# Reciprocal roots by ScalarE's logarithm and exponential with one Newton step, and table loads of four numbers, in a convolution and mixture-of-experts block

**Profile.** The page is one execution under the profiler, slowest core; times in us unless marked ns, Lnnn a source line. Parts: engine busy times, 40 slices in busy tenths (PEclk is TensorE's granted clock), DMA queues, the critical chain, the costliest instruction groups (busy, mean ns, idle before and its releaser), DMA issues.

```text
span 391.4 us, 9513 instructions
## 1 busy us (share of the span) xinstructions
PE 303.8 (78%) x3068; PEld 283.8 (73%) x3068; DVE 296.2 (76%) x490; ACT 217.4 (56%) x530; POOL 221.1 (56%) x234
## 2 busy tenths in 40 slices
PE   2939998497959696309996789999999699992371
PEld 1819997486958695208995779999999699992251
DVE  0199699699589996996886749898898748982392
ACT  1985084574434557544774657777777557772000
POOL 8000000777677388777777777777777746664000
PEclk9975589879578658857999989999999879998555
DMA  8960000111111035225112333333434222101997
GB/s 257 364 191 3 0 2 0 49 55 49 49 55 49 27 88 146 69 68 151 52 55 68 110 104 111 101 90 104 110 91 121 82 73 77 50 28 29 361 379 218
DMA packets 39127, 40.01 MB, mean 102 GB/s; under 512 B 6112, under 2 KB 32098, under 8 KB 39088
## 3 DMA queue, kind: packets, MB, share of 16 engines
q1 hardware_dynamic: 28624, 21.77, 19.5%
q0 software_dynamic: 7232, 13.10, 10.0%
q10 hardware_dynamic: 3232, 4.59, 3.7%
HBM read 22.08 MB, written 18.27 MB: 103 GB/s over the span
## 4 chain that ended last, share of the span: by engine, by line
PE 48%; DVE 22%; issue 11%; ACT 6%; DMA 5%; POOL 4%; SPq 2%; POOLq 0%; ACTq 0%; DVEq 0%
PE ps L542 11%; PE ps L620 5%; DVE pr L744 5%; PE ps L634 5%; PE ps L621 5%; PE ps L633 5%; PE ps L635 5%; PE ps L622 5%; POOL expert_rows L357 4%; DMA w2hi<-expert_rows 3%; PE ps L609 3%; ACT junk L398 3%; DVE xh L787 2%; SPq L306 2%; DMA convw<-in_L_ffn_Wr 1%
## 5 line engine op out<-in xcount | busy, mean ns | idle before, releaser
L331 POOL DMA_INDIRECT slot_rows<-rows,idx x98 | 103.5, 1056 | 94.5 <-DVE idx L838 65.6
L357 POOL DMA_INDIRECT expert_rows<-pr,xa x112 | 108.8, 972 | 42.3 <-issue 35.7
L939 DVE TENSOR_SCALAR pr<-ps,hscale 128x1024 f16<-128x1024 f32 x57 | 73.1, 1283 | 33.1 <-PE ps L635 32.9
L633 PE MATMUL ps<-w2hi,pr 128*128 x448 | 80.2, 223 | 0.0
L634 PE MATMUL ps<-w2lo,pr 128*128 x448 | 80.1, 223 | 0.0
L635 PE MATMUL ps<-w2hi,pr 128*128 x448 | 80.1, 223 | 0.0
L458 ACT ACTIVATE ps<-ps,zscale 128x1024 f32<-128x1024 f32 x58 | 63.0, 1088 | 30.3 <-PE ps L622 30.2
L941 DVE SCALAR_TENSOR_TENSOR pr<-ps,hscale,pr 128x1024 f16<-128x1024 f32 x57 | 73.2, 1284 | 2.0
L542 PE MATMUL ps<-ident,pr 98*128 98x98 f32 x444 | 71.3, 339 | 0.0
L542 PEld LDWEIGHTS ps<-ident,pr 98*128 98x128 f32 x444 | 69.9, 252 | 1.6 <-issue 1.6
L620 PE MATMUL ps<-pr,w1hi 128*128 128x256 f16 x232 | 65.1, 281 | 0.9 <-ACT pr L454 0.5
(11 more groups left out here) (141 smaller groups left out, 413.2 us busy)
## 6 DMA issues: line engine op xcount, KB each, us to landing
xa<-slot_rows SPq DMA_DIRECT2D x59, 130.0 KB, 2.3
big<-expert_rows SPq DMA_DIRECT2D x9, 448.0 KB, 7.1
x_all<-in_x SPq DMA_DIRECT2D x3, 784.0 KB, 13.9
big<-in_L_ffn_W ACTq DMA_DIRECT2D x1, 2048.0 KB, 12.5
out<-x_all SPq DMA_DIRECT2D x4, 490.0 KB, 6.9
expert_rows<-pr,xa POOLq DMA_INDIRECT x112
slot_rows<-rows,idx POOLq DMA_INDIRECT x98
out<-x_all SPq DMA_DIRECT2D x3, 392.0 KB, 8.5
```

The costliest lines, as they stand in the source:

```text
L331: nc.gpsimd.indirect_dma_start(slot_dram, bass.IndirectOffsetOnAxis(idx[b][:, j, q:q + 1], 0), rows[b][:, j, q, :], None).then_inc(s_sc[b] ...
L357: nc.gpsimd.indirect_dma_start(y_dram, bass.IndirectOffsetOnAxis(xg[r][:, u, C:C + 1].bitcast(U32), 0), ysb[r][:, u, :], None, bounds_chec ...
L633: nc.tensor.matmul(dst, hh, hi[c], start=(c == 0), stop=False)
L939: TS(hi, ps_h[k], hscale[:, 0:1], None, ALU.mult).then_inc(s_hh, 1)
```

**Starting point.**

| quantity | value |
|---|---|
| median of 3 runs | 395.39 us (394.18 to 395.42) |
| profiled execution, its own time | 393.21 us |
| its span in the trace | 391.4 us |
| busy: TensorE, VectorE, ScalarE, GpSimd | 303.8, 296.2, 217.4, 221.1 us |
| VectorE idle at a root's first operation (L697) for ScalarE's pixel squares (L398) | 14.1 us, 3 times, longest 8.0 |
| the same for ScalarE's token squares (L417) | 2.4 us, once |
| TensorE idle ahead of a tile's turn (L609), no releaser seen | 24.9 us, 7 times |
| granted clock, mean over the span | 0.832 |

**Computes.**

```python
def _ln_c(v, eps=1e-06):            # over channels; _ln_t does the same on tokens, eps=1e-05
    return (v - mean(v)) / sqrt(var(v) + eps)

# 1: dynamic convolution over time, 4 heads, 5 taps, weights from a softmax
w_logits = einsum('tbc,oc->tbo', xt, W_weight).reshape(T, B, 4, 5)
weights  = softmax(w_logits, axis=-1)
out      = einsum('tbhrk,tbhk->tbhr', windows_of_5_frames, weights)
x = x + out
# 2: mixture of 8 experts, 2 for each token
probs = softmax(xf @ Wr);  w, idx = top_k(probs, 2);  gates = scatter(w, idx)
for expert: acc += g[:, None] * (gelu(xf @ w1, approximate=False) @ w2)
x = x + acc
```

**Change tried.** Each reciprocal root was a bit-trick guess and three Newton steps on VectorE, twelve operations in all. Now ScalarE computes exp(-0.5 ln(v + eps)) behind the last square of each clip, and VectorE does one Newton step in four operations. The guesses y1 and y2 get two buffers each, the two eps come from tiles that GpSimd sets, and the table set with logarithm and exponential, and later that with GELU, is loaded by hand. In the second stage TensorE reads the expert table in loads of four numbers, one in every fourth tile, placed behind the turn of a tile, in place of a load of 16 numbers at the head of each pass.

```diff
@@ ScalarE
-            nc.scalar.activation(tab0[:], ones[:, 0:1], ACT.Exp)
+            act.wait_ge(s_eps, 2)
+            nc.scalar.preload_act_table_set("natural_log_exp_and_others")
...
                 if r1 == NA:
                     ins.then_inc(s_av, 1)
+                    act.wait_ge(s_av, n + 1)
+                    nc.scalar.activation(y1_all[n % 2][:], var1[n % 2][:], ACT.Ln, bias=eps[0][0:P1, :]).then_inc(s_ln1, 1)
+                    act.wait_ge(s_ln1, n + 1)
+                    nc.scalar.activation(y1_all[n % 2][:], y1_all[n % 2][:], ACT.Exp, scale=-0.5).then_inc(s_g1, 1)
...
                 squares(n, len(CR[n]) - 1)
+                v, y = var2[n % 2][:, 0:JN[n]], y2_all[n % 2][:, 0:JN[n]]
+                act.wait_ge(s_sq2, n + 1)
+                nc.scalar.activation(y, v, ACT.Ln, bias=eps[1][:]).then_inc(s_ln2, 1)
+                act.wait_ge(s_ln2, n + 1)
+                nc.scalar.activation(y, y, ACT.Exp, scale=-0.5).then_inc(s_g2, 1)
...
                 if n == CLIPS - 1:
+                    nc.scalar.preload_act_table_set("gelu_and_others")
                     for i in range(2):
                         gelu(i, i)
@@ TensorE
-            for it in range(ITERS):
-                w = experts(it * UN, UN + AHEAD - 1)
-                for r in range(UN):
-                    i = it * UN + r
-                    pe.wait_ge(s_xTc, i + 2)
-                    turn(i + AHEAD, r + AHEAD, it)
-                    pe.wait_ge(s_split, i + 1)
-                    up(i + 2, r + 2, w[r + 2])
-                    down(i, r, w[r])
+            w = dict(enumerate(first))
+            for i in range(SLOT_TILES):
+                it, r = divmod(i, UN)
+                pe.wait_ge(s_xTc, i + 2)
+                turn(i + AHEAD, r + AHEAD, it)
+                if i % 4 == 0:
+                    w.update(enumerate(experts(i + 2, 4), i + 2))
+                pe.wait_ge(s_split, i + 1)
+                up(i + 2, r + 2, w[i + 2])
+                down(i, r, w[i])
@@ VectorE
             def rsqrt(v, y, u, eps, out=None):
-                then(TS(v, v, eps, None, ALU.add))
-                then(TS(y.bitcast(I32), v.bitcast(I32), 1, None, ALU.logical_shift_right))
-                then(TS(y.bitcast(I32), y.bitcast(I32), -1.0, float(MAGIC), ALU.mult, ALU.add))
-                for i in range(3):
-                    then(TT(u, y, y, ALU.mult))
-                    then(STT(out=u, in0=u, scalar=-0.5, in1=v, op0=ALU.mult, op1=ALU.mult))
-                    then(STT(out=y if out is None or i < 2 else out, in0=u, scalar=1.5, in1=y, op0=ALU.add, op1=ALU.mult))
+                then(TT(u, y, y, ALU.mult))
+                then(STT(out=u, in0=v, scalar=eps, in1=u, op0=ALU.add, op1=ALU.mult))
+                then(TS(u, u, -0.5, 1.5, ALU.mult, ALU.add))
+                then(TT(y if out is None else out, y, u, ALU.mult))
@@ VectorE, tap_weights(n) and route(n, b)
-                dve.wait_ge(s_av, n + 1)
+                y1 = y1_all[n % 2]
+                dve.wait_ge(s_g1, n + 1)
...
-                dve.wait_ge(s_sq2, n + 1)
+                y2 = y2_all[b]
+                dve.wait_ge(s_g2, n + 1)
```

More of the change, by code:

```diff
@@ L147, in metaformer @@
         var1 = [sb(f"var1{b}", [P1, J1]) for b in range(2)]
-        y1 = sb("y1", [P1, J1])
+        y1_all = [sb(f"y1{b}", [P1, J1]) for b in range(2)]
+        eps = [sb("eps1", [C, 1]), sb("eps2", [C, 1])]
         u1 = sb("u1", [P1, J1])
@@ L156, in metaformer @@
         var2 = [sb(f"var2{b}", [P2, J2]) for b in range(2)]
-        y2 = sb("y2", [P2, J2])
+        y2_all = [sb(f"y2{b}", [P2, J2]) for b in range(2)]
         u2 = sb("u2", [P2, J2])
@@ L235, in metaformer @@
         s_x0, s_xl = sem("x_first_half_in"), [sem(f"x_in{n}") for n in range(CLIPS)]
-        s_ones, s_pad = sem("ones_set"), sem("pad_set")
+        s_ones, s_pad, s_eps = sem("ones_set"), sem("pad_set"), sem("eps_set")
+        s_ln1, s_ln2, s_g1, s_g2 = sem("pixel_logs"), sem("token_logs"), sem("pixel_root_guess"), sem("token_root_guess")
         s_rt, s_rtc = sem("logit_columns"), sem("logit_columns_kept")
@@ L319, in _ @@
             nc.gpsimd.memset(ones[:], 1.0).then_inc(s_ones, 1)
+            nc.gpsimd.memset(eps[0][:], LN_C_EPS).then_inc(s_eps, 1)
+            nc.gpsimd.memset(eps[1][:], LN_T_EPS).then_inc(s_eps, 1)
             nc.gpsimd.memset(pad[:], 0.0).then_inc(s_pad, 1)
```

**Outcome.** Run time went down by 4.0%.

The changed kernel takes 379.3 us (378.57 to 379.52, four runs) against 395.4 us; the ratio is 0.9597, with a 95% interval of 0.9574 to 0.9619, so 16.1 us are gained. The two profiled executions differ by 14.2 us of span (391.4 to 377.2 us): that of the kernel before was 2 us faster than its median.

A forecast was written before the change was run, and what follows sets the result against it. Up to about 155 us the chain between VectorE, ScalarE and TensorE was taken as the bound, then a TensorE full but for stalls. 395.4 - 9.5 (roots) - 4 (expert stage) = 382 us, range 375 to 390.

The forecast's parts named there:

- What a root costs: Reciprocal roots fed by ScalarE: four VectorE operations 0.84 us, logarithm and exponential with waits 0.5 us, 1.2 us left as gain.
- The front, up to the indices of the last clip: Chain to about 155 us: four roots gain 1.2 us each, three 1.67 us, one is hidden; together about 9.5 us.
- was to be long done: Token roots of clips 0 to 2: logarithm long done, VectorE is the bound, each root gains 1.67 us.
- GpSimd's dispatches come forward by nearly as much: GpSimd's dispatches start from VectorE's indices and come forward by nearly the front's about 9.5 us.
- A load of 16 numbers is 16 serial reads of 0.19 us, and a load of four costs up to 0.8 us: TensorE's expert-stage table loads: 3.1 us stall taken as 16 serial reads; fourteen loads of four, 11 us if nothing hides them.
- 4 us of gain in the expert stage: Expert stage on TensorE: loads of four mostly hidden by queued work, clock stays up; 4 us, middle of zero and 8.
- The rival, a load of four at 1.8 us and an end at 401 us: Expert stage: no read hidden, fourteen loads 25 us against some 10 saved, root's gain used up; slower 0.06.

**Why the prediction was right or wrong.**

The total, 382 us in a range of 375 to 390, held the measured 379.3 us. Several steps on the way did not.

The main cause of the outcome is that the change takes waits out of GpSimd's serial queue of scatters. GpSimd first dispatches the token rows of all clips to the experts and only then scatters the results of the expert tiles; the fifteenth tile needs the buffer of the first, so TensorE can go on with it only behind the last dispatch (7.2 to 7.3 us after its start in every profiled execution). Shorter roots bring the indices of the dispatches forward, so that GpSimd no longer waits for them between clips (7.1 us before) and its first dispatch starts 2.3 us earlier. At the heads of the four passes of the expert stage, two of the table loads of 16 numbers took 3.9 us each and held up TensorE and then GpSimd's scatters of results; these go as well, and the scatters take 144.4 us from first to last in place of 149.8. With the roots alone changed the kernel took 386.06 us, 10.3 us less than before; with the table loads alone 389.9 us, about 6 us less. In the changed kernel a delay of 5 us on VectorE ahead of the last root cost 0.9 us, which is within the noise, while 5.7 us of extra work on GpSimd ahead of the last dispatches cost 7.3 us.

- *What a root costs: 0.5 us for the logarithm and the exponential on ScalarE, 0.84 us for VectorE's four operations.* Right. The last root shows 0.59 and 0.87 us. The logarithm takes 307 ns and the exponential 216 ns. That both can run without a table load between them is what the Trainium skill says of their common set ("ScalarE: Activation LUTs", section "Table sets: the hidden batching unit"); the trace agrees, with two table loads of 1.28 us in the kernel before and two after.
- *The front, up to the indices of the last clip, gains 9.5 us.* Too small for TensorE's start in the expert stage, which came 12.7 us earlier. The missing term is TensorE's clock: in the second clip, 30 tap sums and 6 pixel multiplications took 6.07 and 1.49 us before, at a granted clock of 0.53 (near its lower level, 1.2 GHz), and 3.43 and 0.77 us after, at 1.00 (2.4 GHz), which makes 3.4 us. The other 9.3 us are near the forecast. One root gave less than was forecast for it: at the token root of the first clip VectorE waits 0.36 us for ScalarE's exponential, which was to be long done. Before, TensorE had waited 2.9 us for the clip's masks ahead of the slow stretch. That this wait caused the lower clock was not tested; the same work of the first clip took 3.43 and 0.77 us before and after, but 6.56 and 1.49 us in the execution with the table loads alone changed and 4.88 and 1.49 us with the roots alone, so this term can come and go.
- *GpSimd's dispatches come forward by nearly as much.* This step failed. The last one came forward 7.6 us, against 12.7 us of TensorE's start. A dispatch takes 0.96 us and 0.30 us of gap in the median, 30 us for a clip of 24, and before the change a clip took VectorE only a few microseconds more (GpSimd's two waits between clips were 1.5 and 5.7 us). Once these were gone, GpSimd was the bound, and TensorE's earlier start ended in a longer wait for the fifteenth tile, 9.2 us in place of 3.8. It is luck that the roots alone gained near the forecast 9.5 us (10.3 us): a gain that was missed and a loss that was missed were of like size.
- *A load of 16 numbers is 16 serial reads of 0.19 us, and a load of four costs up to 0.8 us.* This step failed. The same load of 16 took 1.1 to 1.2 us at two heads and 3.9 to 4.2 us at two, and with the start of the two long loads moved by two numbers in the table all took 1.1 to 1.2 us, at 377.22 us for the kernel. The trace had rows for these loads, which would have told it beforehand; the prediction took the price from the stalls. The Trainium skill ("Runtime: NRT & Kernel Launch", section "Instruction fetch mechanics") has about 200 ns for each register loaded, even in bulk, and calls such a read uncached; the table here lies in SBUF. The long loads come near that figure, 3.9 us over 16 numbers, 0.24 us each; the short ones do not, 1.1 us over 16, 0.07 us each, and the measurement decides.
- *4 us of gain in the expert stage.* The size was off by little: about 6 us with the table loads alone changed, and 5.5 us in the trace of the changed kernel from the fifteenth tile to the last scatter. A load of four takes 1.0 us, longer than put down, but most of it hides behind matmuls already issued: the visible stalls are near 0.3 us, and four tiles take 11.87 us (32 tiles from 235.47 to 330.43) against 11.55 between the heads before (14 tiles from 268.30 to 308.72), so that a load costs about 0.3 us.
- *The rival, a load of four at 1.8 us and an end at 401 us.* Not so: 1.0 us, mostly hidden.

**What to carry to other kernels.**

When several engines take turns, look for the queue behind them that would be full if they were faster: here GpSimd's dispatches, at 1.26 us each in the median, had only some 7 us of waits between clips to give, and what TensorE's earlier start won beyond that turned into a longer wait (9.2 us in place of 3.8). Delaying one engine at a time by a known amount shows cheaply which of them sets the end. Read the rows of the register loads themselves before pricing them from stalls, and try another start in the table before splitting a load: here two starts moved by two numbers did as much as loads of four (ratios to the kernel before of 0.9562 and 0.9597).

**What the runs showed of the hardware.**

A load of 16 consecutive numbers from SBUF into TensorE's registers took 1.10 to 1.24 us when it started at a multiple of four numbers of the table (0, 16, 28, 44) and 3.86 to 4.17 us when it started two numbers past one (14, 42), in all three kernels that had such loads (the kernel before, the one with the roots alone changed, and the latter with the two starts moved). The loads of four all started two past a multiple and took 1.0 to 1.15 us; four numbers at 0.24 us, the price in a long load, would be 0.97 us, but a load of four from a multiple was not tried, nor a start one or three numbers past one.
